# A graph layer on 50,000 nodes: rings zeroed by DMA, constants moved later, root taken from the histogram, a shorter lead of edges

## The diff under test

The zeroing of the rings `h_t`, `g_t` and of one slot of `a_t` moves from GpSimd memsets to DMAs out of a zero tile. Only 7 constants are made before the counting starts; the other 7, and the table of passed bounds, come after the first 20 one-hot rows. ScalarE touches its Sign table before it waits for data. ScalarE takes the root and the degree out of the histogram in PSUM, and VectorE inverts the root and refines it; the inverse degree comes after `sum_index`. GpSimd gathers the weights of the first six windows before it reads `general` and branches. `LEAD`, `SCAN_AHEAD` and `GATHER_AHEAD` are one less each, tiles 0 and 1 read 5 and 6 windows, and GpSimd's loops are cut finer, and so is the table of limits.

```diff
-S_LOW, S_SIGNED, S_INVERSE, S_DINV = 5, 23, 25, 33
-CONSTS = 14
+S_LOW, S_SIGNED, S_DINV = 4, 23, 27
+EARLY, CONSTS = 7, 14
-LEAD = 7
-SCAN_AHEAD = 9
-GATHER_AHEAD = 12
+LEAD = 6
+FIRST_READS = (5, 6)
+SCAN_AHEAD = 8
+GATHER_AHEAD = 11
...
-    LOOPS = ((7, 39), (247, 15), (353, 5))
-    POOL_LOOPS = ((31, 2), (43, 3), (61, 5), (91, 7), (133, 10), (193, 8), (247, 15), (353, 5))
+    LOOPS = ((7, 39), (248, 15), (353, 5))
+    POOL_LOOPS = ((43, 1), (49, 1), (55, 2), (67, 3), (85, 5), (115, 8), (163, 12), (248, 15), (353, 5))
...
         def windows_read(t):
+            if t.first < len(FIRST_READS):
+                return FIRST_READS[t.first]
             return WINDOWS if t.off + LEAD - 1 >= WINDOWS else t.first + LEAD
...
+            sp.wait_ge(consts, 3)
             sp.dma_start(w_raw[:, :, :], w.rearrange("(c p) n -> p c n", p=P)).then_inc(w_in, 16)
             sp.dma_start(bias[:, :], b.partition_broadcast(P)).then_inc(b_in, 16)
+            for k in range(HR):
+                sp.dma_start(h_t[:, k, :], zeros[:, :]).then_inc(ring_zeroed, 16)
+            for k in range(GR):
+                sp.dma_start(g_t[:, k, :], zeros[:, :]).then_inc(ring_zeroed, 16)
+            sp.dma_start(a_t[:, AR - 1, :], zeros[:, :]).then_inc(ring_zeroed, 16)
...
-            pool.memset(h_t[:, :, :], 0.0).then_inc(ring_zeroed, 1)
-            pool.memset(h_w[:, :], 0.0).then_inc(ring_zeroed, 1)
-            pool.memset(g_t[:, :, :], 0.0).then_inc(ring_zeroed, 1)
-            pool.memset(a_t[:, AR - 1, :], 0.0).then_inc(ring_zeroed, 1)
+            pool.memset(h_w[:, :], 0.0).then_inc(w_zeroed, 1)
...
-                j = t + LEAD - 1
-                if j.exists(WINDOWS):
-                    pool.wait_ge(a_out[j.slot(AR)], 16 * (j.round(AR) + 1))
-                    pool.sem_inc(paced, 1)
+                late = [Tile(0, j) for j in range(windows_read(t - 1) if t.first else 0, windows_read(t))]
+                for j in [t + LEAD - 1] if t.first >= 3 else late:
+                    if j.exists(WINDOWS):
+                        pool.wait_ge(a_out[j.slot(AR)], 16 * (j.round(AR) + 1))
+                        pool.sem_inc(paced, 1)
...
+            pool.wait_ge(weights_out, 16)
+            for k in range(HR):
+                gather_weights(Tile(0, k))
             pool.wait_ge(general_ready, 1)
             taken = pool.value_load(general[0:1, 0:1], min_val=0, max_val=1)
-            pool.wait_ge(weights_out, 16)
             def gather_all(taken):
-                for k in range(HR):
-                    gather_weights(Tile(0, k))
                 for k in range(HR, SCAN_AHEAD):
                     gather_edges(Tile(0, k))
...
-            act.wait_ge(consts, CONSTS)
+            act.wait_ge(consts, EARLY)
+            nc.scalar.activation(root_of_eps[:, :], eps[:, :], ACT.Sign)
             act.wait_ge(set_up, S_LOW)
...
-            act.wait_ge(set_up, S_INVERSE)
-            nc.scalar.activation(guess[:, :], inverse[:, :], ACT.Sqrt).then_inc(guess_ready, 1)
+            act.wait_ge(hist_ready, 1)
+            nc.scalar.activation(root[:, :], hist_ps, ACT.Sqrt, bias=1.0).then_inc(root_ready, 1)
+            nc.scalar.activation(degree[:, :], hist_ps, ACT.Copy, bias=1.0).then_inc(degree_ready, 1)
...
-            dve.memset(ones[:, :], 1.0).then_inc(consts, 1)
...
-            dve.wait_ge(iotas, 4)
+            dve.wait_ge(iotas, 1)
             dve.tensor_copy(iota_h[:, :], iota_i[:, :]).then_inc(consts, 1)
             dve.tensor_scalar(iota_f[:, :], iota_i[:, 0:P], 0.5, None, ALU.add).then_inc(consts, 1)
...
             for k in range(HIST_UNROLL):
                 one_hot(k, k)
+            dve.wait_ge(iotas, 4)
+            dve.memset(ones[:, :], 1.0).then_inc(consts, 1)
...
+            dve.wait_ge(consts, CONSTS)
+            one_hots(1, 2)
             dve.wait_ge(chunk_ready, 1)
             dve.tensor_scalar(chunk_at[:, :], chunk_ps, float(EP - 1), None, ALU.min).then_inc(chunk_at_ready, 1)
-            one_hots(1, 3)
+            one_hots(2, 4)
...
-            one_hots(3, 5)
+            one_hots(4, 6)
...
-            dve.wait_ge(hist_ready, 1)
-            a = after(dve.tensor_scalar(degree[:, :], hist_ps, 1.0, None, ALU.add))
-            dve.wait_ge(set_up, a)
-            a = after(dve.reciprocal(inverse[:, :], degree[:, :]))
+            dve.wait_ge(root_ready, 1)
+            a = after(dve.reciprocal(guess[:, :], root[:, :]))
+            dve.wait_ge(set_up, a)
+            a = after(dve.tensor_tensor(newton[:, :], guess[:, :], guess[:, :], ALU.mult))
+            dve.wait_ge(set_up, a)
+            dve.wait_ge(degree_ready, 1)
+            a = after(dve.scalar_tensor_tensor(out=newton[:, :], in0=newton[:, :], scalar=-0.5, in1=degree[:, :],
+                                               op0=ALU.mult, op1=ALU.mult))
+            dve.wait_ge(set_up, a)
+            a = after(dve.scalar_tensor_tensor(out=dinv[:, :], in0=newton[:, :], scalar=1.5, in1=guess[:, :],
+                                               op0=ALU.add, op1=ALU.mult))
...
+            dve.reciprocal(inverse[:, :], degree[:, :]).then_inc(inverse_ready, 1)
             dve.wait_ge(w_hi_ready, 1)
             dve.tensor_tensor(w_lo, w_raw[:, :, :], w_hi.bitcast(F32), ALU.subtract).then_inc(w_split, 1)
...
-            pe.wait_ge(consts, CONSTS)
+            pe.wait_ge(consts, EARLY)
...
+            count(0, 1)
             pe.wait_ge(passed_ready, 1)
             nc.tensor.matmul(chunk_ps, passed[:, :], ones[0:EP, 0:1], start=True, stop=True).then_inc(chunk_ready, 1)
+            count(1, EC // HIST_UNROLL)
```

More of the change, by code:

```diff
@@ L161, in gnn_kernel @@
         inverse = sb("inverse", [P, TCOLS], F32)
+        root = sb("root", [P, TCOLS], F32)
         guess = sb("guess", [P, TCOLS], F32)
@@ L227, in gnn_kernel @@
             sem("signed_ready"), sem("hist_ready"), sem("late_ready"), sem("wrong_ready"))
-        guess_ready, weights_out, list_out = sem("guess_ready"), sem("weights_out"), sem("list_out")
+        root_ready, degree_ready, weights_out, list_out = sem("root_ready"), sem("degree_ready"), sem("weights_out"), sem("list_out")
         general_ready, at_ready, sum_index_ready = sem("general_ready"), sem("at_ready"), sem("sum_index_ready")
-        w_hi_ready, w_split = sem("w_hi_ready"), sem("w_split")
-        ring_zeroed = sem("ring_zeroed")
+        inverse_ready, w_hi_ready, w_split = sem("inverse_ready"), sem("w_hi_ready"), sem("w_split")
+        ring_zeroed, w_zeroed = sem("ring_zeroed"), sem("w_zeroed")
         x_in = [sem(f"x_in{k}") for k in range(XR)]
@@ L407, in gather_sums @@
                                         ).then_inc(g_in[t.slot(GR)], 16)
-            pool.wait_ge(ring_zeroed, 4)
+            pool.wait_ge(ring_zeroed, 16 * (HR + GR + 1))
+            pool.sem_inc(paced, 1)
+            pool.wait_ge(w_zeroed, 1)
+            pool.sem_inc(paced, 1)
             pool.wait_ge(source_ready, 1)
@@ L554, in _ @@
             dve.memset(eps[:, :], EPS).then_inc(consts, 1)
-            dve.wait_ge(iotas, 4)
+            dve.wait_ge(iotas, 1)
             dve.tensor_copy(iota_h[:, :], iota_i[:, :]).then_inc(consts, 1)
             dve.tensor_scalar(iota_f[:, :], iota_i[:, 0:P], 0.5, None, ALU.add).then_inc(consts, 1)
[L558 to L565, removed]
+            dve.wait_ge(consts, EARLY)
             dve.wait_ge(edges_in, 16)
-            after(dve.tensor_copy(last_dst[:, :], edge_sb[:, EC - 1, 1:2]))
             a = after(dve.tensor_scalar(part_i[:, :], edge_sb[:, :, 1], 0.5, 1.0 / TILES, ALU.add, ALU.mult))
             dve.wait_ge(set_up, a)
-            dve.tensor_scalar(passed[:, :], bound_f[0:EP, :], last_dst[:, 0:1], None, ALU.is_gt).then_inc(passed_ready, 1)
             a = after(dve.scalar_tensor_tensor(out=left[:, :], in0=part_i[:, :], scalar=-float(TILES),
@@ L594, in _ @@
                 one_hot(k, k)
+            dve.wait_ge(iotas, 4)
+            dve.memset(ones[:, :], 1.0).then_inc(consts, 1)
+            dve.tensor_copy(bound_f[:, :], bound_i[:, :]).then_inc(consts, 1)
+            a = after(dve.tensor_copy(last_dst[:, :], edge_sb[:, EC - 1, 1:2]))
+            dve.tensor_copy(first_node[:, :], node_i[:, 0:1]).then_inc(consts, 1)
+            dve.tensor_scalar(next_node[:, :], node_i[:, 0:1], float(TILES), None, ALU.add).then_inc(consts, 1)
+            dve.tensor_copy(pid_f[:, :], pid_i[:, :]).then_inc(consts, 1)
+            dve.wait_ge(set_up, a)
+            dve.wait_ge(consts, CONSTS - 2)
+            dve.tensor_scalar(passed[:, :], bound_f[0:EP, :], last_dst[:, 0:1], None, ALU.is_gt).then_inc(passed_ready, 1)
+            dve.tensor_scalar(sum_row[:, :], pid_f[:, :], float(-P), None, ALU.add).then_inc(consts, 1)
+            dve.tensor_scalar(ident[:, :], iota_f[:, :], 0.5, pid_f[:, 0:1], ALU.subtract, ALU.is_equal
+                              ).then_inc(consts, 1)
+            dve.wait_ge(consts, CONSTS)
+            one_hots(1, 2)
             dve.wait_ge(chunk_ready, 1)
```

(31 more changed lines are left out.)

## The computation

```python
def gnn(x, edge_index, W, b):            # x [50000, 768], W [768, 768]
    n = x.shape[0]
    loop = jnp.arange(n, dtype=edge_index.dtype)
    src = jnp.concatenate([edge_index[0], loop])
    dst = jnp.concatenate([edge_index[1], loop])
    deg = jax.ops.segment_sum(jnp.ones_like(dst, dtype=x.dtype), dst, num_segments=n)
    deg_inv_sqrt = jnp.where(deg > 0, jax.lax.rsqrt(deg), 0.0)
    norm = deg_inv_sqrt[src] * deg_inv_sqrt[dst]
    h = x @ W
    out = jax.ops.segment_sum(h[src] * norm[:, None], dst, num_segments=n)
    return out + b

return _layernorm(x + gnn(x, edge_index, W, b), axis=-1)
```

## Where the time went without the edit

| quantity | before |
|---|---|
| median of 3 runs | 2852.91 us (2851.81 to 2854.75) |
| the profiled execution | 2853.33 us, span 2851.5 us |
| TensorE (PE) busy | 2778.0 us, 97% of the span |
| VectorE (DVE) busy | 2122.9 us, 74% |
| ScalarE (ACT) busy | 1429.6 us, 50% |
| GpSimd (POOL) busy | 1090.3 us, 38% |
| TensorE's share of the chain that ended last | 95% |
| granted TensorE clock, mean of the span | 0.991 of full speed |

### One profiled run, no edit

The page is one execution under the profiler, slowest core; times in us unless marked ns, Lnnn a source line. Parts: engine busy times, 40 slices in busy tenths (PEclk is TensorE's granted clock), DMA queues, the critical chain, the costliest instruction groups (busy, mean ns, idle before and its releaser), DMA issues.

```text
span 2851.5 us, 50803 instructions
## 1 busy us (share of the span) xinstructions
PE 2778.0 (97%) x14286; PEld 2325.8 (82%) x14286; DVE 2122.9 (74%) x4033; ACT 1429.6 (50%) x2416; POOL 1090.3 (38%) x1180
## 2 busy tenths in 40 slices
PE   7399999999999999999999999999999999999998
PEld 2288888888888888888888888888888888888887
DVE  9578778778877787777777777766666666666665
ACT  8355555555555555555555555544444444444444
POOL 4445455555545555555555555311111111111110
PEclk9699999999999999999999999999999999999999
DMA  3477777777777777777666656544344434444443
GB/s 117 135 236 251 248 246 252 249 245 251 252 246 247 251 251 245 249 250 237 223 208 195 192 193 193 189 138 137 132 137 139 134 133 136 141 132 131 137 136 99
DMA packets 212461, 549.86 MB, mean 193 GB/s; under 512 B 49532, under 2 KB 49785, under 8 KB 212402
## 3 DMA queue, kind: packets, MB, share of 16 engines
q1 hardware_dynamic: 95346, 257.66, 27.1%
q0 software_dynamic: 60096, 138.08, 17.8%
q10 hardware_dynamic: 56976, 153.63, 14.2%
HBM read 411.76 MB, written 254.67 MB: 234 GB/s over the span
## 4 chain that ended last, share of the span: by engine, by line
PE 95%; DMA 2%; DVE 1%; issue 1%; ACT 0%; DVEq 0%; POOL 0%; POOLq 0%; ACTq 0%; SPq 0%
PE o_ps L846 37%; PE o_ps L848 19%; PE o_ps L851 19%; PE o_ps L852 10%; PE z_ps L835 9%; PE z_ps L809 2%; DMA g_t<-window_sums,sum_ring 1%; DMA window_sums<-a_t 1%; DMA h_w<-source_weight,source_ring 0%; DVE yo_t L753 0%; DVE a_t L729 0%; DVE z_t L737 0%; DVE hot_tile L584 0%; DVE yo_t L756 0%; ACT zh_t L495 0%
## 5 line engine op out<-in xcount | busy, mean ns | idle before, releaser
L846 PE MATMUL o_ps<-w_parts,zh_t 128*128 128x512 f32 x4692 | 1502.1, 401 | 0.5 <-DVE yo_t L756 0.4
L846 PEld LDWEIGHTS o_ps<-w_parts,zh_t 128*128 128x128 f32 x4692 | 855.1, 189 | 175.1 <-DVE yo_t L756 0.8
L495 ACT CAST zh_t<-z_ps 128x768 fp32r<-128x768 f32 x391 | 313.1, 801 | 1355.3 <-PE z_ps L835 1355.3
L848 PE MATMUL o_ps<-w_parts,zh_t 128*128 128x512 f32 x2346 | 926.9, 395 | 0.0
L404 POOL DMA_INDIRECT g_t<-window_sums,sum_ring x391 | 416.2, 1064 | 1207.6 <-DMA window_sums<-a_t 560.5
L851 PE MATMUL o_ps<-w_parts,zl_t 128*128 128x512 f32 x2346 | 841.3, 394 | 0.0
L744 DVE TENSOR_TENSOR zl_t<-z_ps,zh_t 128x768 fp32r<-128x768 f32 x391 | 374.5, 958 | 598.2 <-ACT zh_t L495 598.2
L852 PE MATMUL o_ps<-w_parts,zl_t 128*128 128x256 f32 x2346 | 663.3, 283 | 0.0
L851 PEld LDWEIGHTS o_ps<-w_parts,zl_t 128*128 128x128 f32 x2346 | 441.4, 188 | 103.4
L848 PEld LDWEIGHTS o_ps<-w_parts,zh_t 128*128 128x128 f32 x2346 | 440.9, 188 | 102.9
L852 PEld LDWEIGHTS o_ps<-w_parts,zl_t 128*128 128x128 f32 x2346 | 441.8, 188 | 16.7
(11 more groups left out here) (103 smaller groups left out, 916.4 us busy)
## 6 DMA issues: line engine op xcount, KB each, us to landing
x_t<-in_x_dram SPq DMA_DIRECT2D x343, 384.0 KB
out_dram<-yo_t ACTq DMA_DIRECT2D x343, 384.0 KB
window_sums<-a_t SPq DMA_DIRECT2D x256, 384.0 KB, 2.9
x_t<-in_x_dram SPq DMA_DIRECT2D x48, 336.0 KB
out_dram<-yo_t ACTq DMA_DIRECT2D x48, 336.0 KB
g_t<-window_sums,sum_ring POOLq DMA_INDIRECT x391
h_t<-in_x_dram,source_ring POOLq DMA_INDIRECT x256
h_w<-source_weight,source_ring POOLq DMA_INDIRECT x256
```

The costliest lines, as they stand in the source:

```text
L846: nc.tensor.matmul(wide, zh_t[:, k, c, :], part[:, c, 0:WIDE], start=(c == 0 and part is w_hi), stop=False)
L848: nc.tensor.matmul(both, zh_t[:, k, c, :], w_parts[:, c, :, WIDE:D], start=(c == 0), stop=False)
```

## Measured

The edit hardly moved the run time (-0.21%).

The changed kernel takes 2846.84 us (median of 18 runs, 2845.97 to 2848.28) against 2852.93 us (18 runs, 2851.81 to 2854.75). The ratio is 0.9979, 95% interval 0.9972 to 0.9985: 6.1 us faster, where 15.5 us were forecast. The time lies 1.8 us above the upper end of the forecast range.

What follows compares the result with a forecast made beforehand. The prediction took TensorE to set the pace once the tiles run, at 6.94 us a tile. Gains of 6.5 us at the start and 9 us after the histogram took 2852.9 to 2837.4 us; it predicted 2837, range 2830 to 2845.

Steps and rivals of the forecast that it cites:

- No matmul of the tiles is changed, so the change can act only on what lies ahead of tile 0: Tiles: their matmuls stay at 6.94 us a tile, so any gain must come before tile 0's first matmul at 118.31 us.
- The sum: Whole kernel: 6.5 us at the start plus 9 us after the histogram, 15.5 us gained, from 2852.9 to 2837.4 us.
- GpSimd's zeroing holds the cast up: Start: with rings zeroed by DMA, the cast of the node numbers should end near 4.6 us instead of 10.58.
- About 6.5 us gained: Start: net gain from the earlier cast, later constants and earlier function table, less up to 1 us given back.
- the forecast 1.5: Between cast and first count: later constants and the earlier function table take away another 1.5 us of work.
- the up to 1 us given back: Start: the new DMAs and the later neighbour lookup cost up to 1 us of the gain.
- About 9 us gained: After the histogram: fewer windows and scans before tile 0; its gather goes out near 104 us instead of 113.34, old clock.
- the forecast 2.6: After the histogram: the weights are stored 2.6 us earlier.
- Carried to the end since TensorE waits no more afterwards: From tile 0 to the end: the whole 15.5 us gained ahead reaches the kernel's end.
- The general branch: One partition exceeds the tighter limits: some 200 rounds of about 10 us, near 4850 us; chance of slower 0.03.

## Review

### Why the prediction was wrong

**The main cause.** The forecast was 2837 us, and the changed kernel took 2846.8. The change makes the start of the kernel about 13 us shorter and every tile of the long middle 20 ns longer. The second comes from one new scratch tile (`root`) of 1568 bytes declared in the middle of the kernel: it moved the stationary operands of the large matmuls (`zh_t`, `zl_t`, which TensorE loads ahead of each) from a multiple of 128 bytes to 32 bytes past one. The old kernel with an unused tile of that size took 2861.1 us instead of 2853.2, and the changed kernel with the scratch tile declared last took 2840.2 us instead of 2846.8. "Us a tile" below is the time from one tile's first transpose to the next one's.

| start of zh_t past a multiple of 128 bytes | program | us a tile | us |
|---|---|---|---|
| 0 | old | 6.947 | 2852.9 |
| 0 | changed, root declared last | 6.947 | 2840.2 |
| 32 | changed | 6.967 | 2846.8 |
| 32 | old, unused tile of 1568 bytes | 6.967 | 2861.1 |
| 32 | old, 32 unused bytes ahead of zh_t | 6.967 | 2860.7 |
| 64 | changed, root 32 bytes longer | 6.907 | 2825.0 |
| 64 | old, 64 unused bytes ahead of zh_t | 6.907 | 2835.4 |

**"No matmul of the tiles is changed, so the change can act only on what lies ahead of tile 0": the step that failed.** The matmuls are the same instructions on the same shapes, but read from other addresses. TensorE is busy there all the time (500 of 500 us, from 1000 to 1500, in both kernels), so 391 x 0.020 = 7.8 us go straight to the end. The sum put this term at nothing; with it, 2837.4 becomes 2845.2. Padding only ahead of `zh_t` moves the time of a tile as far as moving everything does, so it is these operands' place and not that of the tile before it is turned, or of the DMA buffers (the small statistics tiles behind them moved too, but TensorE reads none of them). What inside TensorE or its reads of SBUF makes the difference was not measured.

**"GpSimd's zeroing holds the cast up": right.** The cast of the node numbers ends 0.22 to 0.23 us after GpSimd's last memset in each of three kernels: 10.58 after 10.36 in the old one, 4.71 after 4.48 in the changed one, 4.07 after 3.85 in the old kernel with its rings zeroed by DMA and nothing else changed. That kernel took 2847.2 us instead of 2853.2. The last memsets of the old kernel:

```profile
8.49 1.87 POOL L347 MEMSET lim<- 128x1 f32 x46
```

The Trainium skill, page "SBUF — State Buffer", section "Who interferes with whom", says that VectorE in a two-port mode and GpSimd lock each other out of a shared pair of ports for whole instructions. This case's rows agree that the cast waits for GpSimd, and they show it held over a run of many memsets: it took 8.55 us beside all of them and 2.04 us beside the small ones alone.

**"About 6.5 us gained" at the start: 7.1 us.** The first count came 7.0 us earlier (7.87 instead of 14.87): 5.9 from the cast, 1.1 instead of the forecast 1.5 from the work between cast and count. The end of the counts came 7.1 us earlier (66.10 + 0.33 instead of 73.23 + 0.33). With the 3.9 MB of zeros the DMA engines were busy until 28 us, and behind the lookup of the neighbour's edges TensorE waited 1.2 us for one-hot rows (before the count at 32.37 us), where the old kernel waited 0.3 us at most between counts; yet the counts took 58.6 us from first to last instead of 58.7, so the up to 1 us given back did not appear.

**"About 9 us gained" after the histogram: 8.5 us for tile 0.** The weights were stored 2.8 us earlier on the old clock (9.9 in all), for the forecast 2.6. Their gathers began 12.6 us earlier, but the scans only 7.7 (86.58 instead of 94.30), since they come behind the split of the weight matrix, as foreseen. The gather of tile 0 went out at 98.40 us instead of 113.34, which is 7.8 us gained on top of the start, for the forecast 9; from there to its first transpose took 4.3 us instead of 5.0. The transpose started at 102.73 instead of 118.31: 15.6 us earlier. That this meets the forecast 15.5 so closely is in part luck, since 0.6 us too little at the start and 0.5 us too much here cancel.

**"Carried to the end since TensorE waits no more afterwards": 2.1 us short by tile 2, the shift aside.** Tile 1 still waits for its own gather, before in the old kernel, then in the changed one:

```profile
122.64 1.54 PE L835 MATMUL z_ps<-ident,z_t 128*128 128x128 f32 x6 [2.81 <-DVE z_t L737]
```

```profile
108.34 1.54 PE L855 MATMUL z_ps<-ident,z_t 128*128 128x128 f32 x6 [4.09 <-DVE z_t L751]
```

The idle time before its transposes is 4.09 us instead of 2.81, which takes 1.3 us of the gain. That the one window fewer stored ahead lengthens it was not tested by itself. Another 0.9 us goes in the first multiplication. TensorE, which since the counts has had only a few short products and the turns of two tiles, starts it at 109.54 us instead of 123.83, and the clock comes up from 0.50 of full speed (1.2 GHz) to 1.00 (2.4 GHz) about 3.4 us later instead of 1.7 (an estimate from the clock of the stretches below). The 1.7 us more at half speed cost half of that, the 0.9 us. The stretches around the rise, of the old kernel and of the changed one (the clock is the third number from the end):

```profile
124.00:126.00 2.00, 2.00 (x7) 1.62 (x7) 0.95 (x1) 1.63 (x2) 1.70 (x2) 0.63 0.92 259
```

```profile
110.00:112.00 2.00, 2.00 (x6) 1.52 (x6) 1.25 (x2) 1.55 (x2) 1.39 (x3) 0.50 0.85 252
112.00:114.00 2.00, 2.00 (x8) 1.56 (x7) 1.61 (x2) 0.00 (x0) 1.70 (x2) 0.74 0.71 203
```

So tile 2 starts 13.4 us earlier, not 15.6. Behind it TensorE still waited 1.6 us in all in the old kernel and 0.4 in the changed one, which gives 1.2 us back. The changed kernel with the old addresses gained 13.0 us in the median of four executions, with an interval from 8.0 to 17.7 us; in its profiled execution the span was 15.5 us shorter than in the old kernel's. So the 20 ns a tile is the shown miss, and the size of what is left beside it is not fixed to better than a few us.

**The general branch**, named as the way to a slower kernel, was not taken: no rows of it show, and the limits held. No run shows the 10 us a round that it was priced with.

### What to carry to other kernels

When an engine is busy from end to end, compare the number of its instructions in the same stretch of both traces before looking for waits: 3616 instead of 3629 matmuls in 700 us pointed to the loss, and the distances of the tiles' first transposes gave its size. A scratch tile, used or not, moves every tile declared behind it; declare new ones last, or pad so that the hot operands keep their place, and try that place as a knob of its own: here 64 unused bytes in front of one operand gave 17.9 us, more than the whole change (15.6 us of it by the shorter tiles). Work on GpSimd can hold up a VectorE instruction beside it (a cast of 2.04 us took 8.55), and zeroing by DMA takes it away.

### What the runs showed of the hardware

- The pace of matmuls with 128 x 128 float32r stationary and 512 columns moving depends on where the stationary operand starts: 4265, 4280 to 4287 and 4217 ns for the 18 with `zh_t` at 0, 32 and 64 bytes past a multiple of 128 (7 kernels). The 12 matmuls with `zl_t`, which moved alike, show no such order: 2109, 2105 to 2115 and 2117 ns. 96 bytes, other sizes and the place of the moving operand were not tried.
- A VectorE cast beside a train of GpSimd memsets ended 0.22 to 0.23 us behind the last of them in three kernels, at 8.55, 2.82 and 2.04 us.
- Some of GpSimd's indirect gathers occupy it far longer than others and end just behind VectorE's work. The last weights' gather to run beside the split of the weight matrix ended 0.86 us behind it in the changed kernel (82.44 + 5.08 = 87.52 against 81.76 + 4.90 = 86.66), and so it was in the old one (0.87: 88.53 + 3.21 against 85.92 + 4.95). The lookup of the neighbour's edges took 9.96, 9.09 and 9.08 us in three kernels: it ended 0.12 us behind a run of one-hot rows with the rings alone zeroed by DMA (21.33 against 11.87 + 9.34 = 21.21) and 0.13 in the changed kernel (27.61 against 27.48), but 0.99 in the old one (28.28 against 27.29). The Trainium skill, page "SBUF — State Buffer", section "SBUF: two separate sides", describes a wait of this kind as descriptors that GpSimd cannot write while VectorE, in a two-port mode, holds the shared ports. The rows agree with it in order for the lookups of two kernels only. Others took their usual 1.0 to 1.1 us beside the same one-hot rows, also without a gap; in the old kernel:

```profile
31.46 9.35 DVE L584 TENSOR_SCALAR hot_tile<-iota_h,dst_tile 125x392 bf16<-125x392 f16 x40 [0.15 <-PE z_ps L809]
...
31.58 1.03 POOL L356 DMA_INDIRECT stream<-edge_list,stream_at  x1 [3.29 <-DVE stream_at L604]
```

and in the changed one:

```profile
42.80 9.42 DVE L587 TENSOR_SCALAR hot_tile<-iota_h,dst_tile 125x392 bf16<-125x392 f16 x40
...
48.72 1.08 POOL L379 DMA_INDIRECT h_t<-in_x_dram,source_ring  x1 [0.30 <-issue]
```

  What makes the lookup long is open: no run here took the VectorE work away.
